# Second layer of ten modifier groups as seven block products, with weights' sums kept in DRAM

### Which function is being tuned?

```python
def _L0_cond_ref(x, lens, target_codes, ...):          # x is (4, 512, 512), H = 2048
    q, k, v = x @ Wq, x @ Wk, x @ Wv
    attn = jax.nn.softmax(jnp.einsum('btd,bTd->btT', q, k) * scale, axis=-1)
    attn_out = jnp.einsum('btT,bTd->btd', attn, v) @ Wp + bp
    cms_out = jax.nn.gelu(attn_out @ cW1 + cb1, approximate=False) @ cW2 + cb2
    cms_out = cms_out + target_embed                   # one-hot rows
    concat = jnp.concatenate([attn_out, cms_out], axis=-1)
    modifier = jax.nn.gelu(concat @ mW1 + mb1, approximate=False) @ mW2 + mb2
    return jnp.clip(x + cms_out + modifier, 0.0, 1.0)
...
# second layer: an adapter of 256 columns chosen by a stream index, residual, layer norm
```

### Which lines change?

For the ten modifier groups 17 to 20 and 25 to 30, the second layer becomes seven block products with sums of hidden blocks (T1 to T4) and of weight blocks. Step j of group g-1 follows product j of group g on TensorE. The sums of weight blocks and their two parts for the six weight sets in use are made in the attention stage and written to DRAM (`w2_kept`), and come back through a ring of four buffers. The six other modifier groups keep the plain form; where such a group follows a seven-step one, its W2 is split after the end of the group. The diff, cut to its core:

```diff
+        H_f = at("H_f", 168, [4, T], F32)
+        T4_hi, T4_lo, T4_f = at("T4_hi", 140, [T], F32R), at("T4_lo", 142, [T], F32R), at("T4_f", 142, [T], F32)
+        ring = [at(f"ring{k}", 189 + 2 * k, [2, 2 * P], F32R) for k in range(4)]
+        mod_f = [at(f"mod_f{k}", 64 + 8 * k, [8, 2 * P], F32) for k in range(2)]
+        mod_lo = [at(f"mod_lo{k}", 64 + 8 * k, [7, 2 * P], F32R) for k in range(2)]
+        mod_hi = at("mod_hi", 80, [7, 2 * P], F32R)
...
+        RUNS = (range(17, 21), range(25, 31))
+        SEVEN = [g for run in RUNS for g in run]
+        FOUR = [g for g in range(MOD0, GROUPS) if g not in SEVEN]
+        tiles_ahead = [8 * g + 6 * len([q for q in SEVEN if q < g]) for g in range(GROUPS)]
+        lows_ahead = [4 * g - len([q for q in SEVEN if q < g]) for g in range(GROUPS)]
...
+            def load_mod(i):
+                if i < 2:
+                    sp.wait_ge(filled, pos[0, "F", KT - 1] + 1)
+                else:
+                    sp.wait_ge(mod_saved, 32 * (i - 1))
+                for k in range(2):
+                    first = 2 * P * PREPARED[i] + P * k
+                    sp.dma_start(mod_f[i % 2][:, 1 - k:8:6, :], mW2[first:first + P, :].rearrange("p (f c) -> p f c", f=2)).then_inc(mod_loaded[i % 2], 16)
+
+            def save_mod(i):
+                sp.wait_ge(mod_lo_made, i + 1)
+                for half, tile in enumerate((mod_hi, mod_lo[i % 2])):
+                    sp.dma_start(w2_kept[i, :, :, 2 * P * half:2 * P * (half + 1)].rearrange("j p c -> p j c"), f32(tile[:, :, :])).then_inc(mod_saved, 16)
+
+            def load_ring(g, j):
+                k, _ = ring_of[g, j]
+                sp.dma_start(f32(ring[k][:, :, :].rearrange("p a c -> p (a c)")), w2_kept[n_pair(g) - PREPARED[0], j]).then_inc(ring_loaded[k], 16)
+
+            def refill(g, *steps):
+                for j in steps:
+                    if (g, j) in ring_next:
+                        sp.wait_ge(out_filled, step(g, j, 1))
...
+            load_mod(0)
+            load_mod(1)
+            save_mod(0)
+            load_mod(2)
+            save_mod(1)
+            load_mod(3)
+            sp.wait_ge(x_split, TT * 2)
+            load_x(2)
+            save_mod(2)
+            load_mod(4)
+            save_mod(3)
+            load_mod(5)
+            save_mod(4)
+            sp.wait_ge(x_split, TT * 3)
+            load_x(3)
+            save_mod(5)
...
+            def mod_sums(i):
+                A12, A11, S1, S2, S4, S3, A22, A21 = [mod_f[i % 2][:, n, :] for n in range(8)]
+                pool.wait_ge(mod_loaded[i % 2], 32 * (i // 2 + 1))
+                pool.tensor_tensor(S1, A21, A22, ALU.add).then_inc(mod_summed, 1)
+                minus(S3, A11, A21, mod_summed)
+                pool.wait_ge(mod_summed, 4 * i + 1)
+                minus(S2, S1, A11, mod_summed)
+                pool.wait_ge(mod_summed, 4 * i + 3)
+                minus(S4, A12, S2, mod_summed)
+
+            def mod_low(i):
+                pool.wait_ge(mod_hi_made, i + 1)
+                lo(mod_lo[i % 2][:, :, :], mod_f[i % 2][:, 0:7, :], mod_hi[:, :, :], mod_lo_made)
...
+            split_xn(0)
+            mod_sums(0)
+            mod_sums(1)
+            mod_low(0)
+            mod_low(1)
+            split_xn(1)
+            mod_sums(2)
+            mod_sums(3)
+            mod_low(2)
+            mod_sums(4)
+            mod_low(3)
+            mod_low(4)
+            split_xn(2)
+            mod_sums(5)
+            mod_low(5)
...
+                if g - 1 in FOUR and g - 2 in SEVEN:
+                    second_lo(second_set(g - 1))
...
-                if MOD0 < g < GROUPS - 1:
+                if MOD0 < g < GROUPS - 1 and g in FOUR and g - 1 in FOUR:
                     second_lo(second_set(g))
...
+            def block_step(g, j):
+                k, use = ring_of[g, j]
+                pe.wait_ge(ring_loaded[k], 16 * use)
+                if j in (0, 1, 4):
+                    c = {0: C21, 1: C11, 4: C22}[j]
+                    pe.wait_ge(gelu_lo_made, lows(g, c))
+                    moving = H_hi[:, c, :], H_lo[:, c, :]
+                else:
+                    name = {2: "T1", 3: "T2", 5: "T3", 6: "T4"}[j]
+                    pe.wait_ge(T_lo_made, lo_T(g, name))
+                    moving = parts_T(name)[:2]
+                for t in range(2):
+                    if j > 1:
+                        pe.wait_ge(summed, step(g, {2: 0, 3: 1, 4: 2, 5: 3, 6: 5}[j], t))
+                    elif g - 1 in SEVEN:
+                        pe.wait_ge(summed, step(g - 1, 6 if j else 4, t))
+                    else:
+                        pe.wait_ge(summed, outputs(g - 1, 1, t if j else 2 + t))
+                    product(bank[(4 if j in (1, 3, 5, 6) else 6) + t][:, :], [((ring[k][:, 0, cols(t)], ring[k][:, 1, cols(t)]), moving)],
+                            first_one=j < 3, joined_group=j >= 3).then_inc(out_filled, 1)
...
+                    for j, i in enumerate(order_of(g)):
+                        product_part(g, i, sources)
+                        block_step(g - 1, j)
...
+            def mod_to_hi(i):
+                if i > 0:
+                    act.wait_ge(mod_saved, 32 * i)
+                act.wait_ge(mod_summed, 4 * (i + 1))
+                act.activation(mod_hi[:, :, :], mod_f[i % 2][:, 0:7, :], ACT.Copy).then_inc(mod_hi_made, 1)
+
+            MOD_HI = {(0, "A", 3): 0, (1, "Q", 3): 1, (1, "A", 1): 2, (2, "Q", 1): 3, (2, "F", 0): 4, (2, "F", 3): 5}
 
             for b, kind, m in order:
                 n = pos[b, kind, m]
+                if (b, kind, m) == (B - 1, "F", 0):
+                    act.wait_ge(mod_saved, 32 * len(PREPARED))
...
+                if c == C12 and g in SEVEN:
+                    act.activation(f, src, ACT.Gelu, bias=bias[:, column:column + 1]).then_inc(gelu_made, 2)
+                    return
...
+            def T_hi(g, name):
+                act.wait_ge(T_made, sums_T(g, name))
+                act.activation(parts_T(name)[0], parts_T(name)[2], ACT.Copy).then_inc(T_hi_made, 1)
...
+            second_hi(second_set(GROUPS - 1))
...
+            def sum_T(g, name):
+                T3_f = parts_T("T3")[2]
+                dst = parts_T("T4" if name == "V" else name)[2]
+                if name == "V":
+                    if g - 1 in SEVEN:
+                        dve.wait_ge(out_filled, step(g - 1, 6, 1))
+                    else:
+                        dve.wait_ge(staged_added, added[0])
+                    a, b, op = s1_t[:, :], gelu_f[:, :], ALU.subtract
+                elif name == "T3":
+                    dve.wait_ge(gelu_made, 2 * gelus(g, C12))
+                    dve.wait_ge(out_filled, step(g - 1, 5, 1) if g - 1 in SEVEN else outputs(g - 1, 1, KT - 1))
+                    a, b, op = u3_t[:, :], u2_t[:, :], ALU.subtract
+                elif name == "T4":
+                    dve.wait_ge(T_made, sums_T(g, "T3"))
+                    a, b, op = dst, T3_f, ALU.subtract
+                elif name == "T1":
+                    dve.wait_ge(out_filled, step(g, 0, 1))
+                    a, b, op = u2_t[:, :], gelu_f[:, :], ALU.subtract
+                else:
+                    dve.wait_ge(out_filled, step(g, 1, 1))
+                    a, b, op = T3_f, gelu_f[:, :], ALU.add
+                dve.tensor_tensor(dst, a, b, op).then_inc(T_made, 1)
+
+            def low_T(g, name):
+                hi, low, f = parts_T(name)
+                dve.wait_ge(T_hi_made, hi_T(g, name))
+                if name == "T3":
+                    dve.wait_ge(T_made, sums_T(g, "T2"))
+                dve.tensor_tensor(low, f, f32(hi), ALU.subtract).then_inc(T_lo_made, 1)
+
+
+            def add_step(g, j):
+                h, first = ((0, 0), (0, 0), (1, 2), (1, 0), (1, 0), (1, 2), (0, 2))[j]
+                if added[0]:
+                    dve.wait_ge(staged_added, added[0])
+                for t in range(2):
+                    dst = acc_of(g, h)[:, first + t, :]
+                    dve.wait_ge(out_filled, step(g, j, t))
+                    dve.wait_ge(summed, step(g, j, t) - 2)
+                    dve.tensor_tensor(dst, bank[(4 if j in (1, 3, 5, 6) else 6) + t][:, :], dst, ALU.add).then_inc(summed, 1)
...
+            def seven_group(g):
+                p = g - 1
+                gelu_low(p, C21)
+                sum_T(p, "V")
+                sum_T(p, "T3")
+                sum_T(p, "T4")
+                add_step(p, 0)
+                sum_T(p, "T1")
+                low_T(p, "T4")
+                join(g, U2)
+                low_T(p, "T1")
+                add_step(p, 1)
+                sum_T(p, "T2")
+                low_T(p, "T3")
+                low_T(p, "T2")
+                add_step(p, 2)
+                add_step(p, 3)
+                join(g, U3)
+                join(g, JC22)
+                gelu_low(g, C11)
+                add_staged(g, step(p, 3, 1))
+                add_step(p, 4)
+                join(g, JC21)
+                gelu_low(g, C22)
```

(173 more changed lines are left out.)

18 lines of the change are left out of this document (9 added, 9 removed).

### What did one profiled run look like?

The page is one execution under the profiler, slowest core; times in us unless marked ns, Lnnn a source line. Parts: engine busy times, 40 slices in busy tenths (PEclk is TensorE's granted clock), DMA queues, the critical chain, the costliest instruction groups (busy, mean ns, idle before and its releaser), DMA issues.

```text
span 1072.0 us, 13168 instructions
## 1 busy us (share of the span) xinstructions
PE 1063.9 (99%) x4753; PEld 881.3 (82%) x4753; DVE 598.1 (56%) x838; ACT 452.6 (42%) x868; POOL 542.0 (51%) x555
## 2 busy tenths in 40 slices
PE   9999999999999999999999999999999999999997
PEld 8888888888888888888888888888878888888886
DVE  4735344395565565566774445555885445545568
ACT  4624336353343333333454333343644433342664
POOL 0501154542243232332798667666997667753406
PEclk9999999999999999999999999999999999999999
DMA  7401010101223213112132221223934221123834
GB/s 276 139 1 40 1 40 20 40 0 45 74 73 123 100 73 108 36 34 65 60 109 84 84 84 66 83 84 140 354 121 167 84 79 55 64 69 147 294 79 157
DMA packets 62063, 100.50 MB, mean 94 GB/s; under 512 B 5680, under 2 KB 35376, under 8 KB 61488
## 3 DMA queue, kind: packets, MB, share of 16 engines
q1 hardware_dynamic: 61424, 98.62, 26.8%
q10 hardware_dynamic: 576, 1.05, 0.3%
HBM read 77.63 MB, written 22.02 MB: 93 GB/s over the span
## 4 chain that ended last, share of the span: by engine, by line
PE 92%; DVE 4%; POOL 3%; issue 1%; ACT 1%; DVEq 0%; ACTq 0%; POOLq 0%
PE bank L736 30%; PE bank L738 30%; PE bank L737 30%; DVE z L1522 1%; DVE stats L1516 1%; PE bank L793 1%; DVE c_T_f L1321 1%; POOL c_B_lo L568 1%; POOL left_c L568 0%; POOL left_x L568 0%; PE bank L762 0%; POOL c_T_lo L568 0%; DVE H_lo L1369 0%; DVE mean_var L1518 0%; POOL W_lo L568 0%
## 5 line engine op out<-in xcount | busy, mean ns | idle before, releaser
L1398 DVE TENSOR_TENSOR acc<-bank,acc 128x512 f32<-128x512 f32 x224 | 151.4, 687 | 88.9 <-PE bank L738 88.2
L736 PE MATMUL bank<-H_hi,W_hi 128*128 128x512 f32 x512 | 199.3, 389 | 0.7 <-POOL W_lo L568 0.7
L737 PE MATMUL bank<-H_lo,W_hi 128*128 128x512 f32 x512 | 199.2, 389 | 0.0
L738 PE MATMUL bank<-H_hi,W_lo 128*128 128x512 f32 x512 | 199.2, 389 | 0.0
L568 POOL TENSOR_TENSOR left_x<-rawX,left_x 128x256 fp32r<-128x256 f32 x144 | 126.8, 881 | 99.7 <-ACT left_x L992 99.7
L992 ACT ACTIVATE left_x<-rawX 128x256 fp32r<-128x256 f32 x144 | 58.0, 410 | 167.9 <-DMA rawX<-mW_dram 86.2
L1381 DVE TENSOR_TENSOR u_t<-bank,s_t 128x512 f32<-128x512 f32 x64 | 44.2, 690 | 131.8 <-PE bank L738 125.1
L736 PEld LDWEIGHTS bank<-H_hi,W_hi 128*128 128x128 f32 x512 | 96.1, 188 | 21.0 <-POOL W_lo L568 1.2
L738 PEld LDWEIGHTS bank<-H_hi,W_lo 128*128 128x128 f32 x512 | 96.1, 188 | 20.1
L737 PEld LDWEIGHTS bank<-H_lo,W_hi 128*128 128x128 f32 x512 | 96.1, 188 | 19.9
L736 PE MATMUL bank<-x_T_hi,left_x 128*128 128x512 f32 x256 | 99.6, 389 | 0.0
(11 more groups left out here) (195 smaller groups left out, 2309.0 us busy)
## 6 DMA issues: line engine op xcount, KB each, us to landing
rawX<-mW_dram SPq DMA_DIRECT2D x16, 512.0 KB, 3.9
rawC<-mW_dram SPq DMA_DIRECT2D x16, 512.0 KB, 5.0
W_raw<-mW_dram SPq DMA_DIRECT2D x16, 512.0 KB, 3.7
xT_raw<-xT_dram SPq DMA_DIRECT2D x4, 1024.0 KB, 8.3
x_raw<-x_dram SPq DMA_DIRECT2D x4, 1024.0 KB, 6.1
rawX<-cW_dram SPq DMA_DIRECT2D x8, 512.0 KB, 3.8
W_raw<-cW_dram SPq DMA_DIRECT2D x8, 512.0 KB, 3.7
out_dram<-z SPq DMA_DIRECT2D x16, 256.0 KB, 2.0
```

The costliest lines, as they stand in the source:

```text
L736: pe.matmul(tile, sh, mh, start=first_one and n == 0, stop=False, skip_group_check=joined_group)
L737: pe.matmul(tile, sh, ml, start=False, stop=False, skip_group_check=joined_group)
L738: last = pe.matmul(tile, sl, mh, start=False, stop=last_one and n == len(terms) - 1, skip_group_check=joined_group)
L1398: op = dve.tensor_tensor(dst, src, dst, ALU.add)
```

### How fast was the old version?

| | |
|---|---|
| profiled execution, its span | 1073.88 us, 1072.0 us |
| PE busy | 1063.9 us (99%), 4753 matmuls |
| VectorE, ScalarE, GpSimd busy | 598.1 us (56%), 452.6 us (42%), 542.0 us (51%) |
| granted TensorE clock, share of full speed | 0.999 |
| chain that ended last | PE 92%, DVE 4%, POOL 3% |
| POOL `W_lo`, 128x1024 (W2 split) | 2475 ns |
| POOL `left_c` low part, 128x256 | 850 ns |
| ACT rounding `x_T_hi`, 128x1024, from 60 to 250 us | 1054 ns |

### Faster or slower?

Slower: a run takes 0.69% more time than it did.

The kernel after the change takes 1081.88 us (median of four runs, 1080.51 to 1082.18), 1.0069 times the kernel before, with a 95% interval of 1.0057 to 1.0081. It is slower by 0.7%, outside the range of 1060.5 to 1074.5 us and on the other side of the forecast. The profiled execution took 1081.59 us with a span of 1079.8 us, 7.8 us more than before.

The account below looks back on a forecast made before the run. The prediction took TensorE to bound the kernel nearly everywhere. Its terms summed as 1073.8 - 13.6 + 2 + 2 + 4 = 1068, rounded towards the smaller losses to 1067.0 us, range 1060.5 to 1074.5.

Parts of the forecast that it names:

- TensorE is the bound, and 60 matmuls are worth 13.6 us: Ten seven-step modifier groups: six matmuls fewer each at 0.227 us, saving 13.6 us, with a group at 28.56 us.
- VectorE is nearly full: Seven-step groups: VectorE's bank and SBUF operations take some 25 of 28.56 us; order holds, 2 us lost in all.
- The term of 2 us: Seven-step groups: loss of 2 us in all from the added work, with under 1 us of slack.
- 2 us where the four-product form comes back: Plain groups after seven-step ones: about 2 us lost, as GpSimd's last W2 split starts after the group before.
- The attention stage loses 4 us: Attention stage: ScalarE waits for each save before the next set, so exponentials come late and transposes wait, 4 us.
- the round: Attention stage, around the third batch: a round of 14 us or more meets gaps of 7 to 11 us.
- The save itself: Attention stage: each set's save of 1.75 MB takes some 8 us, by the 4.0 us of a 1 MB pair.
- The way to the other side: Attention stage: save waits and probability scaling behind GpSimd's low parts cost 16 us, about 1077 us; chance of slower 0.14.
- the two other losses of 2 us: Modifier: 2 us in the seven-step groups and about 2 us where the four-product form comes back.

### Why was the prediction wrong?

The kernel took 1081.88 us where 1067.0 was forecast and the kernel before takes 1073.76. The main cause of the slower time is the order of work in ScalarE's queue, in two places. In the ten seven-step groups the rounding of T1 and T2, which TensorE needs for steps 2 and 3, stands behind roundings of the next group's first-layer weights that wait for a DMA and for GpSimd's sums. With T1 and T2 rounded first and nothing else changed the kernel took 1070.87 us in place of 1081.88, and 12.0 us in these groups came back. In the attention stage a rounding of prepared weights waits 11.44 us for the save of the set before and holds up the exponentials of the third batch. With a second buffer for it, and one GpSimd low part moved ahead, the 7.4 us that this stage lost came down to 0.0. With T1 and T2 rounded first as well it was 0.8 us, and the kernel took 1063.85 us, 1% below the kernel before.

Point by point:

- **TensorE is the bound, and 60 matmuls are worth 13.6 us.** Right. With both places mended a group takes 28.56 us, as forecast, against 29.92 us before. The profiled span then came down by 9.3 us and not 13.6, as other waits stay, of which the longest, for a weight block, is 2.5 us.
- **VectorE is nearly full, at some 25 of 28.56 us; the order of the work holds with under 1 us of slack and loses 2 us.** This is the step that failed. VectorE was busy 23.5 us of 28.56, with all its added work, and was not what TensorE waited for: in the change it idled 3.89 us before T1's low part, waiting for ScalarE, and with T1 and T2 rounded first this wait of TensorE was gone. The term of 2 us measured 12.0 us, and it came from an engine that is busy only 44% of the span. The forecast counted the busy time of each engine and did not lay ScalarE's queue out in order, where T1 and T2 stand behind weights that arrive late; in the kernel before ScalarE already waited 7.96 us for such a load, at no cost. The first group of each run was the worst (waits of 1.91 and 1.83 us); steady groups waited up to 0.64 us plus the restart.
- **2 us where the four-product form comes back.** Too much: waits for the W2 split are 1.2 us in all, against 0.7 before. A wait of 1.7 us for the last weight block of the ring in g = 31 was not in the forecast: that load took 7.7 us, at a time when the adapter's loads run too, against a median of 2.7; that those loads are the reason was not tested.
- **The attention stage loses 4 us, because ScalarE waits for each save before the next set.** The mechanism was right and the size too small: 7.4 us. The term that was mis-sized is the round. The save itself was put at some 8 us and took 6.8; but set 4's sums also wait for a load that waits for the save of set 2, and GpSimd makes the low part of set 3 behind these sums, so from the rounding of set 3 (114.78 us) to that of set 4 (132.84 us) it is 18 us, not 14. On top came the long GpSimd operation beside VectorE's scaling, roughly 2 us (with each low part cut into seven operations the stage lost 5.45 us in place of 7.4), and a spell at half clock after the pause (granted clock 0.50 from 143.9 to 147.7 us).
- **The way to the other side** was named as the waits for saves and the scaling held back, at 16 us in the attention stage, for about 1077 us (1073.8 - 13.6 + 16 is 1076.2, and 1080.2 with the two other losses of 2 us). Those were the mechanisms of that stage, at 7.4 us; alone they would have left the kernel faster (13.6 saved, 7.4 lost). The larger loss, in the groups, was not named.

The sum in profiled spans: 1072.0 + 7.4 (attention stage) - 13.6 (matmuls) + 12.0 (T1 and T2 behind the weights) + 2.0 (the rest, by difference; the waits for the ring, 1.7 us, and for the W2 split, 0.5 us more than before, are about this much) = 1079.8 us.

On ScalarE's queue the Trainium skill, "TensorE: Matmul & The Clock Gate", section "Architectural detail: the array is 16× 32×32, not 1× 128×128", states that ScalarE and VectorE are strict FIFO, that is, they take their instructions in order. The trace agrees: T1's sum was done at 598.29 us, and its rounding started at 602.74 us, after both weight roundings ahead of it.

### What carries over to other kernels?

When work is added to several engines at full TensorE, lay out the order of each in-order queue on the path, not the busy shares: an operation that TensorE needs soon should stand ahead of any that waits for a DMA. Where an engine refills a single buffer that a DMA has to empty, its wait for the DMA also holds all that stands behind it; in this kernel a second buffer, with one low part moved ahead, took that wait off the path. A forecast of a saving in a saturated engine should ask for each new wait what comes after it as well: here two waits of 1.91 and 1.83 us were each followed by a spell at half clock.

### What was not expected of the hardware?

Of three pauses of TensorE of 1.7 to 1.9 us in the kernel after, two cost about as much again. In the stretches below the granted clock was 1.00 until the wait of 1.91 us at 602.5 us, then 0.50 (1.2 of 2.4 GHz), then 1.00:

```profile
600.00:602.30 2.30, 2.30 (x12) 1.77 (x10) 0.00 (x0) 0.42 (x1) 1.41 (x2) 1.00 1.08 379
605.60:608.60 3.00, 3.00 (x9) 2.32 (x8) 1.63 (x2) 1.00 (x3) 3.00 (x5) 0.50 0.33 72
609.50:612.00 2.50, 2.50 (x13) 2.07 (x12) 2.38 (x5) 0.17 (x2) 1.66 (x2) 1.00 0.05 11
```

In the slow spell matmuls followed each other at 0.43 us and not at 0.227 (for instance 606.42 and 606.84 us on TensorE's timeline). The twelve matmuls from 604.46 to 608.88 us took 4.42 us, where twelve at 0.227 us take 2.72: 1.7 us more. After the wait of 1.83 us in g = 26 the clock fell too (0.56 in the stretch from 847.90 to 851.50 us). It did not after the wait of 1.70 us for the ring in g = 31:

```profile
1011.50:1013.00 1.50, 1.50 (x8) 1.21 (x7) 0.89 (x2) 1.50 (x4) 0.28 (x1) 1.00 1.01 412
1013.00:1016.00 3.00, 3.00 (x15) 2.47 (x14) 1.64 (x3) 2.16 (x4) 1.27 (x1) 1.00 1.04 421
```

After a wait of 0.64 us in g = 19 it also stayed at 1.00, in the stretch from 639.70 to 645.00 us.

VectorE's scaling of one row block took 0.49 us in the kernel before. In the change it took 3.48 us beside one GpSimd operation of 4.02 us that had begun 0.82 us earlier, and with that operation in seven pieces 0.76 to 0.89 us. With the second buffer it began late in such an operation and took 1.03 us. In the change and with the second buffer it ended 0.28 us after the GpSimd operation. The Trainium skill, "SBUF — State Buffer", section "Who interferes with whom", states that a `tensor_scalar` operation of VectorE can run in a mode that uses two ports, and that in such a mode whichever of VectorE and GpSimd issues first has the shared ports for its whole instruction while the other is blocked. These durations agree; which mode the scaling ran in, no run here shows.
